# A hybrid attention and expert kernel: the four scatters of a batch spread over a step, and the token add moved one step earlier

**Profile.** How to read it: one execution, slowest core, us unless ns; L and a number is a source line. 1 busy time by engine, 2 the same in 40 slices (tenths; PEclk the granted TensorE clock), 3 DMA queues, 4 the chain that set the end, 5 groups by cost and what they waited for, 6 DMA issues and landing times.

```text
span 996.1 us, 22049 instructions
## 1 busy us (share of the span) xinstructions
PE 802.0 (81%) x6228; PEld 572.2 (57%) x6254; DVE 632.8 (64%) x2330; ACT 475.8 (48%) x1130; POOL 434.3 (44%) x509
## 2 busy tenths in 40 slices
PE   3899899876199999826998999998989269999930
PEld 1555556553199999712555545555544159999930
DVE  3557777654256666546787867677874436666657
ACT  3466666643033333312777756567766223333323
POOL 3004444434645555522245554445232516666643
PEclk9899999996599999955999978699997679999975
DMA  7454444521467777424434433334320167777754
GB/s 214 113 122 122 126 124 130 133 56 33 135 207 232 231 226 233 151 69 141 134 97 141 133 92 91 91 117 122 94 77 23 60 186 234 223 233 231 228 173 119
DMA packets 111634, 141.89 MB, mean 142 GB/s; under 512 B 14912, under 2 KB 90560, under 8 KB 108992
## 3 DMA queue, kind: packets, MB, share of 16 engines
q1 hardware_dynamic: 102224, 121.10, 42.5%
q0 software_dynamic: 9088, 18.89, 5.8%
q10 hardware_dynamic: 256, 1.08, 0.4%
HBM read 102.88 MB, written 36.66 MB: 140 GB/s over the span
## 4 chain that ended last, share of the span: by engine, by line
PE 58%; DVE 12%; issue 11%; DMA 7%; ACT 5%; POOL 3%; SPq 3%; ACTq 0%; POOLq 0%; DVEq 0%
PE attn L1345 14%; PE score L1336 7%; PE max L1336 7%; PE attn L700 6%; PE max L666 6%; PE score L642 4%; DVE mx L929 4%; PE misc L736 3%; PE misc L708 3%; POOL xs L1203 2%; PE attn L1327 2%; PE misc L766 2%; DMA qst<-mparts 2%; DMA qst<-scr 1%; PE misc L757 1%
## 5 line engine op out<-in xcount | busy, mean ns | idle before, releaser
L929 DVE TENSOR_REDUCE mx<-max 128x2 f32<-128x512 f32 x352 | 238.2, 683 | 104.2 <-PE max L666 101.6
L429 ACT ACTIVATE prob<-score 128x512 f32<-128x512 f32 x352 | 204.8, 600 | 122.0 <-PE score L642 120.4
L1428 POOL DMA_INDIRECT ys<-yt,idw x156 | 150.2, 963 | 149.6 <-DVE yt L1399 124.2
L338 POOL TENSOR_TENSOR rstd<-rstd,halfm 128x2 f32<-128x2 f32 (+1 forms) x65 | 51.3, 789 | 303.4 <-DVE rstd L331 303.2
L666 PE MATMUL max<-kst,qst 72*128 72x256 bf16 (+2 forms) x768 | 148.7, 285 | 13.5 <-DVE mx L929 6.0
L1345 PE MATMUL attn<-wsl,prob 128*128 128x128 f32 x1248 | 152.7, 276 | 0.0
L1203 POOL DMA_INDIRECT xs<-row,index x128 | 126.6, 989 | 47.1 <-issue 28.7
L1345 PEld LDWEIGHTS attn<-wsl,prob 128*128 128x128 f32 x1248 | 146.5, 193 | 0.1
L642 PE MATMUL score<-qst,kst 74*128 74x256 bf16 (+2 forms) x768 | 144.7, 279 | 2.1 <-ACT prob L429 0.6
L1364 ACT ACTIVATE prob<-score,wsl 128x256 f32<-128x256 f32 x78 | 37.0, 474 | 219.2 <-PE score L1336 219.2
L700 PE MATMUL attn<-prob,vaug 128*32 128x256 f32 (+1 forms) x1536 | 124.6, 398 | 1.1 <-ACT prob L429 0.7
(11 more groups left out here) (138 smaller groups left out, 1175.2 us busy)
## 6 DMA issues: line engine op xcount, KB each, us to landing
wsl<-in_wall SPq DMA_DIRECT2D x78, 578.0 KB, 4.0
scr<-parts SPq DMA_DIRECT2D x32, 384.0 KB, 2.6
qst<-scr SPq DMA_DIRECT2D x64, 192.0 KB
xt<-xs SPq DMA_DIRECT2D x78, 132.0 KB
kst<-scr SPq DMA_DIRECT2D x16, 576.0 KB
row<-row SPq DMA_DIRECT2D x32, 128.0 KB, 3.6
yg<-ys SPq DMA_DIRECT2D x32, 128.0 KB, 2.5
kst<-scr SPq DMA_DIRECT2D x16, 192.0 KB
```

Source lines behind the costliest of these rows:

```text
L338: nc.gpsimd.tensor_tensor(rstd[:, which, slot, :, 1], rstd[:, which, slot, :, 0], half, ALU.pow)\
L429: nc.scalar.activation(prob[:, g % 2, k, :], pS[(g * NB + k) % 2][:, :], ACT.Exp)\
L929: nc.vector.tensor_reduce(mx[:, sl[4], a:a + 2 * n - 1:2], pM[(g * NB + k) % 2][:, :].rearrange("p (h w) -> p h w", h=n), axis=AX.X, op=AL ...
L1428: nc.gpsimd.indirect_dma_start(out=ys, out_offset=bass.IndirectOffsetOnAxis(ap=idw[:, k, c, 0:1].bitcast(U32), axis=0), in_=yt[:, k, c, :] ...
```

**Old kernel.**

| | us |
|---|---|
| median of three runs | 1004.37 |
| lowest and highest of them | 1001.39, 1009.29 |
| the profiled execution | 997.92 |
| its span, first to last instruction | 996.1 |

**Task.**

```
x = x + attn_a(layernorm(x))   # 8 heads of 16, causal, with a head-wise geometric term in the scores
x = x + ffn(layernorm(x))      # 8 experts, 2 chosen per token, then a layer norm with gamma and beta
x = x + attn_b(layernorm(x))   # 16 heads of 8, not causal
x = x + ffn(layernorm(x))      # the same experts
```

**Patch.** In the first attention the stage SEND becomes a stage of its own (9), a step after RTE, so the pipeline has one stage and one step more. GpSimd's step begins with the copy of the token numbers (`number`) there, and the four scatters stand each behind a count of exponentials: (LAST 1,0), (LAST 1,2), (EXPS 0,1), (EXPS 0,2). The power of the attention's norm goes behind the first, that of the router's norm behind the last.

In the second attention the stages stay. GpSimd's scatters stand behind (EXPS 0,2), (EXPS 1,0), (EXPS 1,2) and (EXPS 2,2); the power "n" and COMBINE's work go between the third and the fourth. VectorE's token add moves from the batch in RTE, behind `send_to(1)`, to the batch in OUT, at the end of the step before. `t_stats(0..2)` and `t_stats(3)` move up in the step, `send_to` moves down. ScalarE does `values` before `experts_input`. In both attentions `experts_input` waits for a count of `id_done` that is lower by one.

```diff
-OUTPUT, ROUTE, SEND = (7, 6), (8, 7), 8
-STAGES = 9
+OUTPUT, ROUTE, SEND = (7, 6), (8, 7), (9, 8)
+STAGES = 10
-STAGES_OF = (PIPE, PIPE + 1)
+STAGES_OF = (PIPE + 1, PIPE + 1)
...
-                        act.wait_ge("id_done", V[RTE] - 1)
+                        act.wait_ge("id_done", V[RTE] - 2)
...
+                    values()
                     experts_input()
-                    values()
...
                     maxima(0, 0)
                     shift(0)
+                    shift(1)
+                    t_stats(0)
+                    maxima(0, 1)
+                    t_stats(1)
                     send_to(0)
-                    shift(1)
-                    maxima(0, 1)
+                    maxima(0, 2)
+                    t_stats(2)
                     send_to(1)
-                    x_ready()
-                    maxima(0, 2)
+                    maxima(0, 3)
                     send_to(2)
-                    t_stats(0)
-                    maxima(0, 3)
-                    t_stats(1)
+                    maxima(1, 0)
                     send_to(3)
-                    maxima(1, 0)
-                    t_stats(2)
+                    t_stats(3)
+                    maxima(1, 1)
                     send_to(4)
-                    maxima(1, 1)
                     norms(-1)
                     maxima(1, 2)
-                    t_stats(3)
...
                     maxima(3, 3)
+                    x_ready()
...
+                def paced(st, g, k):
+                    if st in on_:
+                        pool.wait_ge("exp_done", e0 + (b[st] * G + g) * NB + k + 1, apart=True)
...
                 if li:
                     if RTE in on_:
                         pool_rstd(pool, TN, "t", V[RTE], sl[RTE])
-                    send()
-                if which:
-                    pool_rstd(pool, which, "n", v, slot)
-                if COMBINE in on_ and li and not early(li, s, on_):
-                    normalise(pool, nc.gpsimd, b[0], slot)
-                    scale(pool, nc.gpsimd, b[0], slot)
-                    shift_and_add(pool, nc.gpsimd, b[0], slot)
-                if not li:
+                    number()
+                    send(0, 0, EXPS, 0, 2)
+                    send(0, 1, EXPS, 1, 0)
+                    send(1, 0, EXPS, 1, 2)
+                    if which:
+                        pool_rstd(pool, which, "n", v, slot)
+                    if COMBINE in on_ and li and not early(li, s, on_):
+                        normalise(pool, nc.gpsimd, b[0], slot)
+                        scale(pool, nc.gpsimd, b[0], slot)
+                        shift_and_add(pool, nc.gpsimd, b[0], slot)
+                    send(1, 1, EXPS, 2, 2)
+                else:
+                    number()
+                    send(0, 0, LAST, 1, 0)
+                    if which:
+                        pool_rstd(pool, which, "n", v, slot)
+                    send(0, 1, LAST, 1, 2)
+                    send(1, 0, EXPS, 0, 1)
+                    send(1, 1, EXPS, 0, 2)
                     if OUT in on_:
                         pool_rstd(pool, TN, "t", V[OUT], sl[OUT])
-                    send()
```

More of the change, by code:

```diff
@@ L1017, in send_to @@
                 def send_to(i):
-                    st = SEND if li else RTE
+                    st = SEND[li] if li else RTE
                     if st not in on_:
@@ L1070, in x_ready @@
                 def x_ready():
-                    if TNS not in on_:
+                    if OUT not in on_:
                         return
                     if li:
-                        dve.wait_ge("on_done", B + (b[TNS] + 1) * 2)
-                        more = on[:, sl[TNS], :, :]
+                        dve.wait_ge("on_done", B + (b[OUT] + 1) * 2)
+                        more = on[:, sl[OUT], :, :]
                     else:
@@ L1079, in x_ready @@
                         more = misc(li, "pr", T).rearrange("p (c d) -> p c d", c=QC)
-                    nc.vector.tensor_tensor(x[:, tok(b[TNS]), :], x[:, tok(b[TNS]), :], more, ALU.add)\
+                    nc.vector.tensor_tensor(x[:, tok(b[OUT]), :], x[:, tok(b[OUT]), :], more, ALU.add)\
                         .then_inc(s_("x_ready"), 1)
@@ L1179, in pool_attention, with number @@
         def pool_attention(pool, li):
-            OUT, RTE = OUTPUT[li], ROUTE[li]
+            OUT, RTE, SND = OUTPUT[li], ROUTE[li], SEND[li]
+            L = LAYERS[li]
+            G, NB = L["groups"], L["banks"]
+            e0 = counts_of(li)[0]
             def step(s, m, on_):
                 b, sl, V = names(li, s, m)
-                def send():
-                    if SEND not in on_:
+                def paced(st, g, k):
+                    if st in on_:
+                        pool.wait_ge("exp_done", e0 + (b[st] * G + g) * NB + k + 1, apart=True)
+                def number():
+                    if SND not in on_:
@@ L1187, in send @@
                         return
-                    slot = sl[SEND]
+                    slot = sl[SND]
                     if li == 0 and isinstance(s, int):
                         pool.wait_ge("weights_in", 16 * 6)
[L1191 to L1195, removed]
+                    pool.wait_ge("index_done", V[SND])
@@ L1196, in send @@
+                    if not isinstance(s, int) or b[SND]:
+                        pool.wait_ge(f"scat{(slot - 1) % RING}", sent(b[SND] - 1, (slot - 1) % RING, li))
+                    pool.wait_ge(f"t_cp{slot}", nth(b[SND], slot, li) * 16)
                     if li == 0 and isinstance(s, int):
                         pool.wait_ge("flags_set", 2)
-                    nc.gpsimd.tensor_copy(row[:, slot, :, :, P].bitcast(I32), ids[:, tok(b[SEND]), :])\
+                    nc.gpsimd.tensor_copy(row[:, slot, :, :, P].bitcast(I32), ids[:, tok(b[SND]), :])\
@@ L1199, in send @@
                         .then_inc(s_("id_done"), 1)
[L1200 to L1205, removed]
+                    pool.wait_ge("id_done", V[SND], apart=True)
@@ L1207, in step, with send @@
+                def send(c, k, st, g, bank):
+                    if SND not in on_:
+                        return
+                    slot = sl[SND]
+                    paced(st, g, bank)
+                    nc.gpsimd.indirect_dma_start(
+                        out=xs, out_offset=bass.IndirectOffsetOnAxis(ap=index[:, slot, c, k:k + 1], axis=0),
+                        in_=row[:, slot, c, k, :], in_offset=None).then_inc(s_(f"scat{slot}"), 16)
                 which, v = both_norms(li, b, V, on_)
```

**Estimate beforehand.** Second attention bound by TensorE and VectorE exchanging banks, losing time to a 1.31 us gap before the transposes and clock falls. From 997.92, 9.8 off for order gives 988.1, 18.5 for clock 969.6; forecast 970, range 960 to 998.

**Effect.** The edit saved 3.8% of the run time.

The changed kernel takes 968.55 us (median of four runs, 962.90 to 972.43); the kernel before took 1006.83 beside it. The ratio is 0.962, with a 95% interval from 0.954 to 0.970. A ratio leaves out runs over 1.5% above the fastest of the same kernel, which here are the executions with more falls of the clock, so the medians tell the whole effect and a ratio the part without them. The forecast was 970. The profiled execution took 965.28 us with a span of 963.4, against 997.92 and 996.1 before.

A forecast was written before the change was run, and what follows sets the result against it.

The forecast's parts named there:

- The clock: Second attention: with TensorE's gap before the transposes nearly closed, both stretches at 1.2 GHz go, 18.5 us off.
- the sentence on the median: Median is 6.4 us above the profiled execution, nearly one more slow step's price; a kernel without them should lose that too.
- The order's gain: Second attention: earlier bias lets TensorE start the transposes sooner, 0.75 us a step, 9.8 us over 13 steps.
- the cost of 0.43 us: Second attention: maximum (0,2) on VectorE is read 0.43 us later behind the moved moments, so TensorE reaches the transposes later.
- nothing more: Second attention: queries_keys, waiting for send_to(1) behind maximum (0,2), would add no delay beyond the 0.43 us.
- The rule against the change: Second attention: a scatter beside VectorE's moved moments could wait 0.47 us, up to 6 us in all; not in the sum.
- Pacing at 0: Second attention: spreading the first three scatters and placing the power "n" on GpSimd costs and gains 0.
- The power: Second attention: with the fourth scatter ahead, GpSimd's power ends at about 561.1, so VectorE waits 0.3 us, 0.7 at worst.
- the cover: Second attention: VectorE's 2.16 us idle after maximum (1,3) absorbs its wait for the power; without it 4 to 9 us.
- The first: Rival, second attention: gap shrinks but the clock still falls, only the order's gain stays; 980 to 997 us, chance 0.31.
- The second and third: Rivals, second attention: gain eaten by waits, 997 to 1012 us, 0.14; GpSimd's queue becomes the bound, 1013 to 1024, 0.10.

The follow-up runs named there:

- e5_fill: Kernel before, with ten unneeded matmuls on TensorE ahead of the wait before the second attention's transposes; 977.14 us, ratio 0.984.
- e6_reopen: Changed kernel with three unneeded ScalarE operations ahead of the input of the experts in the second attention; 1006.57 us.
- e8_after_n: Changed kernel with the second attention's fourth scatter moved from behind COMBINE's work to right behind the power "n"; 964.64 us.
- e1_order_only: Kernel before with only the second attention's new VectorE and ScalarE order and lower id_done count, scatters in one burst; 972.79 us, ratio 0.979.
- e2_pace_only: Changed kernel with VectorE's and ScalarE's second-attention orders set back, spread scatters and lower id_done count kept; 1013.70 us, ratio 1.016.
- e9_split: Changed kernel with four unneeded ScalarE operations and one unneeded matmul splitting TensorE's idle time before the second attention's transposes; 1029.76 us.
- e3_swap_only: Kernel before with only ScalarE's values put ahead of the input of the experts in the second attention; 976.58 us.

**Why the prediction was right, point by point.**

**The number: near, in part by luck.** The sum gave 969.6 for the profiled execution, and that took 965.28: 3.7 us more came from the clock, 0.8 less from the order, and 1.4 from outside the second attention, where I had 0. The median lies 3.3 above the profiled execution, as two of the four runs took 972 us at a mean clock of 0.904, like those with the late fall. Without them it would have come out some 3 us lower.

**The clock: right, and larger than its term.** The mechanism, that the falls come with the gap, is shown from both sides: filled without any shortening (e5_fill) the clock stays, opened again (e6_reopen) it falls. The term was 18.5 us, read from two stretches; the profile lost 22.2, as a third, short stretch near 747 us went too. By the median it is more: single runs of the kernel before lie between 978.28 us at a mean clock of 0.907 and 1017.04 at 0.861. That fits the sentence on the median, that it held about one more slow step than the profiled execution; as those runs have no profile, it isn't shown. Nor does a gap always bring a fall: four of the 18 runs took 978 to 983 us at 0.902 to 0.908.

**The order's gain: 9.0 us for 9.8, but not from the step as I built it.** At equal clock the second attention went from 250.76 (e5_fill) to 241.73. The steady step gave 0.54 us (18.22 to 17.68) where I had 0.75, and two steps near the end, without COMBINE's work, gave 1.5 each. The mis-sized term is the cost of 0.43 us. TensorE arrives at the transposes 0.67 us later than before, counted from the step's first `logits` matmul. I had looked at maximum (0,2) and bank (1,0); TensorE waits a bank earlier, at 554.86, for maximum (0,1), which now stands behind `t_stats(0)`, and bank (0,3) comes 0.28 late there. `queries_keys` then comes 0.57 late, where I wrote "nothing more". It waits for `send_to(1)` (L1036), which ended late, as the epsilon ahead of it took 0.66 us for 0.15 beside the fourth scatter. That scatter I had costed on GpSimd's side alone. With the scatter elsewhere (e8_after_n) the delay is 0.26 in all, and the step 17.29, 0.39 shorter; the epsilon still took 0.33 there, up to the end of GpSimd's add beside it.

**The rule against the change.** By it a scatter would wait for VectorE; the scatters between 505 and 760 us now last from 952 to 1232 ns, with a median of 959 (958 in the earlier trace rows), so that one waits for 0.27 us at most. It is VectorE that waits. Line L331 from 505 to 660 us (ns: shortest, median, longest), before, after, and in e1_order_only:

```profile
L331 DVE TENSOR_SCALAR rstd<-mv x15: 146/159/166, 505.4 to 650.5; 128x2 f32<-128x2 f32 x8, 128x4 f32<-128x4 f32 x7
```

```profile
L331 DVE TENSOR_SCALAR rstd<-mv x17: 148/397/655, 513.4 to 655.5; 128x4 f32<-128x4 f32 x9, 128x2 f32<-128x2 f32 x8
```

```profile
L331 DVE TENSOR_SCALAR rstd<-mv x17: 146/164/166, 513.5 to 655.3; 128x4 f32<-128x4 f32 x9, 128x2 f32<-128x2 f32 x8
```

The group mixes two shapes. In the changed kernel five epsilons of 128x2 and six of 128x4 lie in a scatter from 0.45 to 0.73 us after its start, and each ended within 0.03 us of the scatter's end. The Trainium skill, SBUF — State Buffer, section SBUF: two separate sides, has VectorE's and GpSimd's shared ports as a lock: of two instructions that need them, the one that starts first holds them for its whole length, and the other waits. These rows fit that, with the scatter as the holder in its later part; of an indirect DMA the section tells only as the one that waits.

**Pacing at 0: right within what can be told.** The run e2_pace_only gains nothing, and e1_order_only has steps as long as the changed kernel's. They are as long for another reason, though: with the scatters in a burst VectorE's token add runs into GpSimd's multiplication and takes 0.85 us instead of 0.41 (at 552.24, the multiplication from 552.08 to 552.81), and bank (0,3) is 0.68 late. By these rows, what spreading gave there it took back at the epsilon.

**The power, the cover, ScalarE, the first attention.** The power ended at 557.74, right ahead of the bias at 557.84: VectorE didn't wait, where I had 0.3 under cover. The sum took 0.73 us instead of 1.06. The bias is there 1.6 us before ScalarE wants it, and the copy's lower count costs nothing. The first attention's steps are 12.52 us for 12.5; that its phase and the start gave 2.45 us was not foreseen, and most of it (1.57) lies ahead of the first `logits`. Its cause wasn't looked for.

**The rivals.** The first, that the clock falls all the same, is true of a single late fall in some executions (5 us), behind the 0.94 and 0.46 us of idle time in the last steps, which the change leaves. The second and third didn't come: GpSimd's power is early.

**What to carry to other kernels.**

A gap on TensorE that comes back in every step may cost more than its length: 1.3 us here, and in some steps 7 or 8 more through the clock, so look at the matmuls right behind it. Filling the gap with work of no use tells the clock's share from the order's. When an operation is moved along its queue, look at what the other engine does beside its new place, in both directions: 0.15 us of a small instruction became 0.66.

**What the runs showed of the hardware.**

- A VectorE operation of 128x2 or 128x4 elements that began 0.45 to 0.73 us into an indirect DMA issued by GpSimd lasted until that DMA's end: up to 655 ns for 146. In the kernel before and in e1_order_only, where no scatter lies beside it, it took 166 at most. Lying in a scatter isn't enough: in the changed kernel one that began 0.12 us into a scatter (at 655.52) took 0.15 us, and one 0.20 us into it (at 738.88) 0.16.
- One program's clock differs from execution to execution: the kernel before had a mean of 0.860 to 0.908 over 18 runs, and its time followed, 1017 to 978 us. The tail of the second attention has the same sequence on TensorE in two executions of the changed kernel, with the same idle times of 0.94 and 0.46 us, and the clock fell in one and not in the other.
- One matmul (0.28 us in the trace) in the middle of 1.39 us of idle time didn't hold the clock (e9_split). With one piece of 0.98 to 1.25 us a step (e3_swap_only) it held in the profiled execution, and by the mean clock in most others.
